# Four row tiles for the first k and v convolutions of a fused image network on eight cores

## The chip, the cores and the metric

The kernel runs on all 8 cores of one Trainium2 chip. Each core computes one of the eight images of the batch on its own; nothing passes between cores. The metric is the time of the slowest core in microseconds (us) on the device, as the median of several runs. The engines are TensorE (PE; its weight loads stand in the profile as PEld), VectorE (DVE), ScalarE (ACT), GpSimd (POOL) and SyncE (SP), which here issues the DMA transfers.

## The reference

Four residual layers follow one another, each on a group-normalised input; the change lies in the first. Cut to what matters, that layer is:

```
x = x + L0(gn(x))                        # x: 8 images, 32 channels, 128 x 128
def L0(x, q_w, q_dw, kv_w, kv_dw, ...):
    q  = dw3x3(conv1x1(x, q_w), q_dw)                # 32 -> 32 channels, then per channel
    kv = dw7x7(conv1x1(x, kv_w), kv_dw)              # 32 -> 64 channels, then per channel
    k, v = kv[:, :c], kv[:, c:]
    out = ifft2(fft2(patches8x8(q)) * fft2(patches8x8(k))).real
    return conv1x1(layer_norm(out) * v, proj_w) + proj_b
```

## The kernel before

**Layout.** The image lies in four bands of 32 rows: partition 32 g + channel holds band g. The normalised input `xn` is cut into five pieces of 8 rows per band, which overlap into the neighbours' rows as the 7x7 window wants; the first half of the image needs pieces 1, 2 and 0 and the second half adds 3 and 4. The 1x1 convolution is done with the *image* as the stationary operand: a chunk of 128 pixels (two 8x8 blocks, so 128 columns) of all four bands is loaded as weights, and a block-diagonal weight matrix `wkv` (4 copies of 16 k and 16 v channels, so 128 columns) is the moving operand. One fp32 matmul is two records in the trace, each with a weight load of its own. The result has pixels in partitions, which the depthwise convolution and the Fourier transform then contract over.

**Jobs.** `JOBS` lists window jobs by part `(half, cc)`, where `cc` is which 16 of the 32 channels: a KV job is one piece's four chunks into one PSUM bank (L640), a SIDE job the blocks at the right edge (L644), a Q job the same for q (L651). Part (0, 0) has 7 KV and SIDE jobs and 8 Q jobs, part (0, 1) again 7 KV and SIDE jobs. `JOB_BANK` deals them over banks 0 to 3; ScalarE empties each bank into `kvt` (L1034, L1038) or `qt` (L1041) and raises `win_ev`.

**Order on TensorE.** `group_norm(0)`; `make_tq` (tables for q, L600, banks 5, 6, 7, 4); all jobs of part (0, 0); `make_tk` (tables for k, L615, two fillings of the same four banks); then eight steps `patch_conv(n)`, n = 0 to 7, of the first half. A step is 64 records of L682 (k and v against the tables `tk` and `tv`, 64 columns wide, two column tiles) and 16 of L693 (q). `BETWEEN` puts the jobs of part (0, 1) behind steps 0, 1 and 2, and those of part (1, 0) behind steps 3 to 7. The second half and the three other layers follow.

**Who waits for whom in a step.** Step n writes banks 4 and 5 or 6 and 7, so its k/v matmuls wait until ScalarE has emptied step n - 2 (`k_ev`, `v_ev`: L1056, L1060), and its q matmuls until VectorE's `product(n - 2)` (L1325) is done (`spec_ready`). VectorE comes to product(0) only after `make_tk`'s eight copies (L1408) and `batch_norms` (L1236 to L1248), a chain of tiny operations on 128x1 vectors that passes once through GpSimd (L1735), which then goes on to cut the q strips of the second half (`cut_q(1)`, L1677).

**Odd windows.** Steps 0, 1, 4 and 5 read the even 8x8 blocks, steps 2, 3, 6 and 7 the odd ones. The odd array is the even one moved by 64 partitions, made by two DMAs for each piece and `cc` (L515, L518; 64 partitions x 1152 and 1148 values). SP issues them as each piece's jobs are emptied; the steps wait on `odd_land`. SP works through one list, so whatever stands behind a wait there waits too, among it `x_rows` (L523), which brings the image back in another layout for GpSimd to add a bias.

Of the kernel before, what the change touches and what calls it, by code (L numbers as in the profile page):

```python
# [7 lines left out]
ACT = mybir.ActivationFunctionType  # L8
# [3 lines left out]
P = 128  # L12
# [53 lines left out]
def window_jobs(half, cc):  # L66

    kv = [(KV, i, mg) for mg in range(2) for i in NEW_PIECES[half]]
    kv.insert(len(NEW_PIECES[half]), (SIDE, NEW_PIECES[half], None))
    return kv + [(Q, row, wg) for wg in range(NQP // NWP) for row in range(2)] if cc == 0 else kv  # L70


JOBS = [(part, job) for part in PARTS for job in window_jobs(*part)]
FIRST_JOB = {part: min(n for n, (p, _) in enumerate(JOBS) if p == part) for part in PARTS}
END_JOB = {part: 1 + max(n for n, (p, _) in enumerate(JOBS) if p == part) for part in PARTS}
N_KV = {part: sum(p == part and job[0] != Q for p, job in JOBS) for part in PARTS}
LAST_BANKS = 4, 5, 6, 7, 6
JOB_BANK = [n % WINDOW_BANKS if p != PARTS[-1] else LAST_BANKS[n - FIRST_JOB[PARTS[-1]]] for n, (p, _) in enumerate(JOBS)]
N_JOBS = len(JOBS)
# [16 lines left out]
def spread(first, end, n):  # L96

    return [(first + (end - first) * i // n, first + (end - first) * (i + 1) // n) for i in range(n)]


ODD_Q = END_JOB[1, 0] - NQP // NWP
BETWEEN = spread(FIRST_JOB[0, 1], END_JOB[0, 1], STEPS - 1) + spread(FIRST_JOB[1, 0], ODD_Q, STEPS) + [(ODD_Q, END_JOB[1, 0])]
NB = BANK // C
# [25 lines left out]
def columns(parts):  # L129
    at, out = 0, {}  # L130
    for name, n in parts:
        out[name] = (at, n)
        at += n
    return out, at
# [5 lines left out]

DATA, N_DATA = columns([("wkv", 2 * P), ("wq", P), ("proj", BLK * C), ("alpha", EXPERTS), ("ln_w", C), ("ln_b", C)]
                       + [(v, 1) for v in VECS])
# [10 lines left out]
GNB = 4  # L153
TABLE_BANKS = (5, 6, 7, 4)
K_BANKS = TABLE_BANKS + (5, 4, 6, 7)

# [10 lines left out]
def build(nc, bands_in, rows_in, data_in, const_in, late_data_in, late_const_in, ktoep_in, qtoep_in, vtab_in, experts_in, out):  # L167
    ctx = ExitStack()
    with ctx:
# [56 lines left out]
        cw["l3a"], cw["l3b"] = conv_w(l3w[:, 0:CW]), conv_w(l3w[:, CW:2 * CW])  # L226
        wkv, wq = d("wkv").rearrange("p (s n) -> p s n", s=2), d("wq")
        w3, proj = d("w3"), d("proj").rearrange("p (g o) -> p g o", g=BLK)
# [59 lines left out]
        def by_pixel(bank):  # L288
# [34 lines left out]
            sem(n) for n in ("xn_pad", "xn_act", "xn_dve", "xn_upper", "xn_lower", "xn_pool", "qs_pool", "qs_edge"))  # L323
        win_full, win_ev = sem("win_full"), sem("win_ev")
        odd_land = {part: sem("odd_land%d%d" % part) for part in PARTS}
        kv_full, q_full, k_ev, spec_ready, v_ev = (sem(n) for n in ("kv_full", "q_full", "k_ev", "spec_ready", "v_ev"))
# [91 lines left out]
        def slot(i, cc):  # L418

            return SLOTS // 2 * cc + min(i, N_PIECES - 1 - i)  # L420

        def slot_pair(half, cc, h):

            a, b = sorted((slot(2 * half + h, cc), slot(2 * half + h + 1, cc)))
            return slice(a, b + 1)
# [64 lines left out]
        def _(sp):  # L490
# [13 lines left out]
            for h, m in enumerate(MKV):  # L504
                sp.dma_start(tvv[0:m, h].rearrange("p c m -> p (c m)"), vtab_in[sum(MKV[:h]):sum(MKV[:h + 1])]).then_inc(vtab_land, 16)

            def odd_windows(part):

                for i in NEW_PIECES[part[0]]:
                    even, odd = (kvt_flat[:, slot(i, part[1]), e] for e in range(2))  # L510
                    sp.wait_ge(win_ev, piece_jobs(part, i))
                    done = 32 * NEW_PIECES[part[0]].index(i)
                    if part[0] == 1 and done:
                        sp.wait_ge(odd_land[part], done)
                    sp.dma_start(odd[0:NF], even[NF:P]).then_inc(odd_land[part], 16)  # L515
                    if part[0] == 1:
                        sp.wait_ge(odd_land[part], done + 16)
                    sp.dma_start(odd[NF:P, 0:C * NE - BLK], even[0:NF, BLK:]).then_inc(odd_land[part], 16)  # L518
# [5 lines left out]

            odd_windows((0, 0))

# [3 lines left out]
            for n in range(STEPS - 1):  # L530
                x_rows(n)
            odd_windows((0, 1))
            for n in range(STEPS - 1, CH):
# [39 lines left out]
        def _(pe):  # L573
# [30 lines left out]
            def make_tk():  # L604

                pe.wait_ge(ktoep_land, 16)
                for n in range(TK):
                    h, i = n // (TK // 2), n % (TK // 2)
                    if h == 0:
                        pe.wait_ge(tq_ev, i + 1)  # L610
                        pe.wait_ge(tq_swap, i + 1)
                    else:
                        pe.wait_ge(tk_ev, 1 + K_BANKS.index(K_BANKS[n]))
                    for c in range(BANK // P):
                        last = nc.tensor.matmul(ps[0:MKV[h], K_BANKS[n], P * c:P * (c + 1)], ktoep[h][:, BANK // P * i + c, :], basis,  # L615
                                                start=True, stop=True)
                    last.then_inc(tk_full, 1)
# [10 lines left out]
            def window_job(n):  # L628
# [3 lines left out]
                bank = ps[:, JOB_BANK[n], :]  # L632
                if jobs_in_bank(JOB_BANK[n], n):
                    pe.wait_ge(win_ev, jobs_in_bank(JOB_BANK[n], n))
# [20 lines left out]
            def windows(first, end):  # L655
                for n in range(first, end):
                    window_job(n)

            def patch_conv(n):

# [8 lines left out]
                if odd:  # L669
                    pe.wait_ge(odd_land[part], 32 * len(NEW_PIECES[half]))  # L670
                    if half == 1:
                        pe.wait_ge(odd_land[0, cc], 32 * len(NEW_PIECES[0]))
                else:
                    pe.wait_ge(win_ev, FIRST_JOB[part] + N_KV[part])
# [157 lines left out]
            pe.wait_ge(data_land, 16)  # L832
            windows(0, END_JOB[0, 0])
            make_tk()
# [183 lines left out]
        def _(act):  # L1018
# [26 lines left out]
            def windows(first, end):  # L1045
                for n in range(first, end):
                    window_job(n)

            def patch_conv(n):
                half, cc, step = STEP_ORDER[n]  # L1050
# [49 lines left out]
            for n, bank in enumerate(TABLE_BANKS):  # L1100
# [3 lines left out]
                                     ACT.Copy).then_inc(tq_swap, 1)  # L1104
            windows(0, END_JOB[0, 0])
            for n in range(2 * STEPS):
# [125 lines left out]
        def _(dve):  # L1232
# [167 lines left out]
            for n, bank in enumerate(TABLE_BANKS):  # L1400
                c0 = BANK // NF * n
                dve.wait_ge(tq_full, n + 1)
                nc.vector.tensor_copy(tqv[0:MQ, c0:c0 + BANK // NF, 0:NF], ps[0:MQ, bank, :].rearrange("p (c m) -> p c m", m=NF)).then_inc(tq_ev, 1)
            for n in range(TK):
                h, i = n // (TK // 2), n % (TK // 2)
                c0 = BANK // NF * i
                dve.wait_ge(tk_full, n + 1)
                nc.vector.tensor_copy(tkv[0:MKV[h], h, c0:c0 + BANK // NF, :].rearrange("p c m -> p (c m)"), ps[0:MKV[h], K_BANKS[n], :]  # L1408
                                      ).then_inc(tk_ev, 1)
# [627 lines left out]
```

## Time and profile before

| | |
|---|---|
| median of 3 runs | 310.52 us (310.35 to 310.74) |
| the profiled execution | 310.72 us, its slowest core's span 308.9 us |
| busy, PE / PEld / DVE / ACT / POOL | 297.3 / 202.3 / 204.7 / 146.7 / 129.5 us |
| granted TensorE clock | 0.998 to 1.000 of 2.4 GHz on all cores |

All times below are of that execution's slowest core, from the first instruction of its span. PE is the busiest engine, but a matmul's record overlaps with the next one, so what a stretch of matmuls costs is read from the start of one group to the start of the next in the chain of waits, not from the mean duration.

### The profile page before, as it was taken

How to read it: one execution, taken by the hardware profiler on the slowest of the kernel's cores; microseconds unless marked ns; L12 is line 12 of the kernel's file. 1: busy time of each engine (PE TensorE's matmuls, PEld its weight loads, DVE VectorE, ACT ScalarE, POOL GpSimd, SP SyncE). 2: the span in 40 equal slices, each digit the busy share in tenths (PEclk: the TensorE clock that was granted, in tenths of full speed). 3: DMA queues.
4: the chain of work that ended last, by engine and by line, in shares of the span. 5: the costliest groups of instructions: out<-in, count | busy, mean ns of one | idle time of the engine just before them, and what ended most of it. 6: DMA issues, size and time to landing. Idle time of an engine off the chain costs nothing.

```text
span 308.9 us, 10045 instructions; the slowest of 8 cores (307.4 to 308.9 us)
## 1 busy us (share of the span) xinstructions
PE 297.3 (96%) x4366; PEld 202.3 (65%) x4366; DVE 204.7 (66%) x385; ACT 146.7 (47%) x275; POOL 129.5 (42%) x171
## 2 busy tenths in 40 slices
PE   8989999999999998899999999999999999899995
PEld 3589999999599893767873423335433334478694
DVE  2650568244696679785107809966999799897565
ACT  1076159788568582476342045200875300474841
POOL 2091077574943467273001052000900485692463
PEclk9999999999999999999999999999999999999999
DMA  6999603933343009304420004700036200037633
GB/s 177 287 332 317 163 2 107 230 111 103 77 117 82 4 2 284 79 4 96 98 67 2 0 0 97 177 11 0 3 78 142 65 0 2 2 80 183 161 137 138
DMA packets 11212, 31.04 MB, mean 100 GB/s; under 512 B 1856, under 2 KB 3392, under 8 KB 10592
## 3 DMA queue, kind: packets, MB, share of 16 engines
q1 hardware_dynamic: 11120, 30.27, 36.7%
q8 instruction: 34, 0.56, 0.8%
q0 software_dynamic: 48, 0.13, 0.1%
q14 instruction: 10, 0.08, 0.1%
HBM read 12.92 MB, written 2.10 MB: 49 GB/s over the span
## 4 chain that ended last, share of the span: by engine, by line
PE 69%; DVE 13%; issue 6%; DMA 4%; ACT 2%; SPq 2%; POOL 2%; POOLq 0%; ACTq 0%; DVEq 0%
PE ps L767 21%; PE ps L682 10%; PE ps L782 7%; PE ps L640 6%; PE ps L651 5%; PE ps L806 4%; DMA arena<-q_toeplitz 3%; DVE xs L1553 3%; PE ps L615 2%; PE ps L698 2%; PE ps L706 2%; DVE xs L1562 1%; PE ps L900 1%; PE ps L693 1%; PE ps L792 1%
## 5 line engine op out<-in xcount | busy, mean ns | idle before, releaser
L767 PE MATMUL ps<-arena 128*32 128x512 f32 (+3 forms) x840 | 84.4, 556 | 0.4 <-DMA arena<-arena 0.3
L767 PEld LDWEIGHTS ps<-arena 128*32 128x32 f32 x840 | 32.0, 108 | 50.2 <-issue 47.2
L682 PE MATMUL ps<-arena,tv 128*64 128x64 f32 x512 | 33.0, 223 | 0.0
L682 PE MATMUL ps<-arena,tk 128*64 128x64 f32 x512 | 33.0, 223 | 0.0
L682 PEld LDWEIGHTS ps<-arena,tk 128*64 128x64 f32 x512 | 31.2, 138 | 1.5 <-issue 0.4
L682 PEld LDWEIGHTS ps<-arena,tv 128*64 128x64 f32 x512 | 31.3, 138 | 1.1 <-issue 1.1
L1056 ACT ACTIVATE arena<-ps 64x512 f32<-64x512 f32 (+1 forms) x40 | 23.5, 588 | 17.4 <-PE ps L682 16.9
L1325 DVE TENSOR_TENSOR arena<-ps,arena 64x256 f32<-64x256 f32 x32 | 13.5, 422 | 15.7 <-ACT arena L1056 15.4
L1794 POOL TENSOR_TENSOR xs<-xs,arena 128x256 f32<-128x256 f32 x16 | 13.9, 897 | 22.6 <-DVE xs L1553 22.6
L577 PE MATMUL ps<-tk 128*128 128x512 f32 (+1 forms) x42 | 21.6, 652 | 1.5 <-DVE tk L1381 1.5
L1027 ACT ACTIVATE arena<-xs,small 128x512 f32<-128x512 f32 (+2 forms) x18 | 12.1, 756 | 22.1 <-DVE small L1291 22.1
L1652 POOL TENSOR_TENSOR small<-small,const 128x1 f32<-128x1 f32 x4 | 2.2, 562 | 48.0 <-DVE small L1287 48.0
L806 PE MATMUL ps<-arena,tq 128*32 128x256 f32 (+1 forms) x256 | 22.0, 380 | 0.0
L806 PE MATMUL ps<-arena,l3w 128*32 128x256 f32 (+1 forms) x256 | 22.0, 380 | 0.0
L782 PE MATMUL ps<-arena 128*32 128x192 f32 (+4 forms) x432 | 20.6, 352 | 0.4 <-DVE arena L1301 0.4
L640 PE MATMUL ps<-data,arena 128*128 128x128 f32 x160 | 20.4, 279 | 0.4 <-ACT arena L1038 0.4
L1706 POOL TENSOR_TENSOR arena<-arena,data 128x256 f32<-128x256 f32 x16 | 11.6, 724 | 21.5 <-ACT arena L1060 21.5
L640 PEld LDWEIGHTS ps<-data,arena 128*128 128x128 f32 x160 | 18.7, 192 | 1.7 <-issue 0.8
L782 PEld LDWEIGHTS ps<-arena 128*32 128x32 f32 x432 | 16.3, 111 | 5.1 <-issue 1.2
L1195 ACT ACTIVATE arena<-xs,small 128x512 f32<-128x512 f32 (+2 forms) x9 | 6.5, 759 | 23.4 <-DVE small L1291 23.4
L1829 POOL TENSOR_TENSOR arena<-arena 128x512 f32<-128x512 f32 x8 | 9.8, 1236 | 14.0 <-ACT arena L1228 14.0
L1670 POOL TENSOR_SCALAR arena<-xs,small 64x512 f32<-64x512 f32 (+2 forms) x18 | 15.1, 852 | 0.7 <-DVE small L1291 0.6
(174 smaller groups left out, 606.5 us busy)
## 6 DMA issues: line engine op xcount, KB each, us to landing
arena<-arena SPq DMA_DIRECT2D x32, 132.0 KB, 2.4
arena<-arena SPq DMA_DIRECT2D x16, 196.0 KB, 3.0
arena<-arena SPq DMA_DIRECT2D x10, 288.0 KB, 5.0
arena<-arena SPq DMA_DIRECT2D x10, 287.0 KB, 5.1
arena<-k_toeplitz SPq DMA_DIRECT2D x1, 2048.0 KB, 16.4
tv<-v_table SPq DMA_DIRECT2D x2, 1024.0 KB, 21.2
xs<-x_rows SPq DMA_DIRECT2D x8, 256.0 KB, 3.7
arena<-arena SPq DMA_DIRECT2D x16, 119.0 KB, 2.3
```

Of the source, the lines that this page charges most:

```text
L577: nc.tensor.matmul(ps[:, bank, 0:cols], rows[:, 0:P], rows[:, 0:cols], start=True, stop=True)
L640: last = nc.tensor.matmul(bank.rearrange("p (c j g) -> p c j g", j=WJ, g=BLK)[:, :, m, :], xn_flat[:, i, at:at + P], wkv[:, cc], start=Tru ...
L651: last = nc.tensor.matmul(bank[0:MQ].rearrange("p (c j g) -> p c j g", j=WJ, g=BLK)[:, :, m, :], qs[:, j, y0:y0 + WINQ, :].rearrange("p y ...
L682: last = nc.tensor.matmul(ps[NF * v:NF * (v + 1), b, c:BANK:NCH], t[:, h, ch0 + c, :], kvt[:, slot_pair(half, cc, h), odd, v, ch0 - CC * c ...
L767: last = nc.tensor.matmul(ps[C * r:C * (r + 1), n if bank is None else bank, W * q.start:W * q.stop], w[:, r, dx, :], buf[:, q0 + q.start: ...
L782: last = nc.tensor.matmul(o, w[:, r, dx, :], eighths(buf[:, q0 + q.start:q0 + q.stop, x0:x0 + W])[:, :, :, s0:s1], start=(dx == 0), stop=( ...
L806: last = nc.tensor.matmul(ps[C * r:C * (r + 1), bank, W * q.start + par:W * q.stop:2], table, buf[:, q0 + q.start:q0 + q.stop, x0:x0 + W - ...
L1027: nc.scalar.activation(nin[0][:, q0:q1, LEFT:LEFT + W], xq[:, q0:q1, :], ACT.Identity, bias=nmr, scale=rstd).then_inc(nin_a, 1)
L1056: last = nc.scalar.activation(spec[to:to + p1 - p0, :, sub, ch0:ch0 + NCH], bank[p0:p1], ACT.Copy)
L1325: last = nc.vector.tensor_tensor(part, bank[NF * s:NF * (s + 1)], part, ALU.mult)
L1670: nc.gpsimd.tensor_scalar(nin[1][0:64, q0:q1, LEFT:LEFT + W], xq[0:64, q0:q1, :], rstd[0:64, :], nmr[0:64, :], ALU.mult, ALU.add).then_inc ...
L1794: last = nc.gpsimd.tensor_tensor(x, x, e[:, :, 2 * par:2 * par + W // 2], ALU.add)
```

## The change

For the first half, the KV and SIDE jobs of both `cc` are taken out of `JOBS` and replaced by four "first jobs", one for each of the pieces 1, 2 and 0 and one for the sides. A first job gives each band its own matmul: 32 partitions of one chunk (32x128) are the weights, and `wkv_rows`, the plain 32x64 matrix of all k and v channels, repeated for each band, moves. The four bands stand at partitions 0, 32, 64 and 96, so they are four row tiles of the array, and band g writes bank g (0 to 3). A filling holds a whole piece for both halves of the channels, 512 values per partition in each of four banks. ScalarE empties banks 0 and 1, VectorE banks 2 and 3, two instructions each; of the sides, VectorE empties all in three. The Q jobs move to the table banks 5, 6, 7, 4 and stand two behind each first job. The odd windows of the first half become six DMAs of two slots each, issued when all four first jobs are emptied. The packed weights grow by 64 columns.

```
-            windows(0, END_JOB[0, 0])
+            for n in range(len(FIRST_KV)):
+                first_job(n)
+                windows(2 * n, 2 * n + 2)
             make_tk()
...
+            def first_job(n):
+                if n:
+                    pe.wait_ge(first_ev_dve, n)
+                    pe.wait_ge(first_ev_act, n)
+                kind, i = FIRST_KV[n]
+                if kind == KV:
+                    xn_ready(i)
+                    blocks = [(i, m) for m in range(NM)]
+                else:
+                    blocks = [(piece, NM) for piece in sorted(NEW_PIECES[0])]
+                for at, (piece, m) in enumerate(blocks):
+                    for g in range(BLK):
+                        last = nc.tensor.matmul(ps[:, g, 2 * C * at:2 * C * (at + 1)], xn_flat[C * g:C * (g + 1), piece, P * m:P * (m + 1)],
+                                                wkv_rows[C * g:C * (g + 1), :], start=True, stop=True)
+                last.then_inc(first_full, 1)
...
+                act.wait_ge(first_full, n + 1)
+                for cc in range(2):
+                    last = nc.scalar.activation(first_windows(FIRST_KV[n][1], cc, 0), first_banks(cc, 0), ACT.Copy)
...
+                dve.wait_ge(first_full, n + 1)
+                if kind == KV:
+                    for cc in range(2):
+                        last = nc.vector.tensor_copy(first_windows(i, cc, BLK // 2), first_banks(cc, BLK // 2))
...
+                sp.wait_ge(first_ev_dve, len(FIRST_KV))
+                sp.wait_ge(first_ev_act, len(NEW_PIECES[0]))
+                for at, i in enumerate(NEW_PIECES[0]):
...
+                    sp.dma_start(odd[0:NF], even[NF:P]).then_inc(odd_land[0, 0], 16)
+                    sp.dma_start(odd[NF:P, :, 0:C * NE - BLK], even[0:NF, :, BLK:]).then_inc(odd_land[0, 0], 16)
```

On TensorE, between `make_tq` (first row) and `make_tk` (last row), before:

```order
L600 MATMUL ps<-arena 100x128 x16
L640 MATMUL ps<-data,arena 128x32x4 x12
L644 MATMUL ps<-data,arena 128x128 x3
L640 MATMUL ps<-data,arena 128x32x4 x12
L651 MATMUL ps<-data,arena 100x32x4 x32
L615 MATMUL ps<-arena 128x128 x32
```

And of the change, where L706 is the first jobs, L685 the Q jobs and L646 `make_tk`:

```order
L632 MATMUL ps<-arena 100x128 x16
L706 MATMUL ps<-data,arena 128x64 x32
L685 MATMUL ps<-data,arena 100x32x4 x8
L706 MATMUL ps<-data,arena 128x64 x32
L685 MATMUL ps<-data,arena 100x32x4 x8
L706 MATMUL ps<-data,arena 128x64 x32
L685 MATMUL ps<-data,arena 100x32x4 x8
L706 MATMUL ps<-data,arena 128x64 x12
L685 MATMUL ps<-data,arena 100x32x4 x8
L646 MATMUL ps<-arena 128x128 x32
```

So 27 k and v matmuls become 108 narrower ones, in four groups among the Q jobs; the 27 of part (0, 1), which stood behind steps 0 to 2, are gone.

On ScalarE, from the q tables' second copies (L1103) to the end of step 3's copies, before:

```order
L1103 ACTIVATE tq<-ps 100x8x32 x4
L1034 ACTIVATE arena<-ps 128x32x16 x3
L1038 ACTIVATE arena<-ps 128x32x4 x3
L1034 ACTIVATE arena<-ps 128x32x16 x3
L1041 ACTIVATE arena<-ps 100x32x16 x8
L1056 ACTIVATE arena<-ps 64x2x32x8
...
L1034 ACTIVATE arena<-ps 128x32x16 x2
...
L1034 ACTIVATE arena<-ps 128x32x16
L1038 ACTIVATE arena<-ps 128x32x4 x3
...
L1034 ACTIVATE arena<-ps 128x32x16 x3
```

And of the change (L1109 empties a first job, L1097 is the Q jobs' L1041, L1119 and L1123 are L1056 and L1060):

```order
L1166 ACTIVATE tq<-ps 100x8x32 x4
L1109 ACTIVATE arena<-ps 128x32x8x2 x2
L1097 ACTIVATE arena<-ps 100x32x16 x2
L1109 ACTIVATE arena<-ps 128x32x8x2 x2
L1097 ACTIVATE arena<-ps 100x32x16 x2
L1109 ACTIVATE arena<-ps 128x32x8x2 x2
L1097 ACTIVATE arena<-ps 100x32x16 x4
L1119 ACTIVATE arena<-ps 64x2x32x8
L1119 ACTIVATE arena<-ps 32x2x32x8 x2
L1123 ACTIVATE arena<-ps 64x32x8 x2
```

Behind the last row the same three rows follow for steps 1, 2 and 3 with nothing between them. VectorE gets the six copies of first jobs and three of sides between `make_tq`'s copies and `make_tk`'s.

In SP's list, the windows of the first half and `x_rows`, before:

```order
L505 DMA tv<-v_table 128x2048 x2
L515 DMA arena<-arena 64x1152 [waits win_ev]
L518 DMA arena<-arena 64x1148
...
L523 DMA xs<-x_rows 128x512 [waits qs_edge,kv_full,xn_act,xn_dve]
L523 DMA xs<-x_rows 128x512 [waits kv_full] x2
...
L523 DMA xs<-x_rows 128x512 [waits kv_full] x5
```

The pair L515, L518 stands three times ahead of `x_rows` and three times between its third and fourth. Of the change:

```order
L528 DMA tv<-v_table 128x2048 x2
L537 DMA arena<-arena 64x2x1152 [waits first_ev_act,first_ev_dve]
L538 DMA arena<-arena 64x2x1148
L537 DMA arena<-arena 64x2x1152
...
L556 DMA xs<-x_rows 128x512 [waits qs_edge,kv_full,xn_act,xn_dve]
L556 DMA xs<-x_rows 128x512 [waits kv_full] x7
```

The pair without a wait stands twice. All of the first half's odd windows now stand ahead of `x_rows`, behind one wait for the last first job.

## Rows read from the trace of the kernel before

**Rows 1.** The page: busy time of the span, and the granted clock by slice.

```profile
PE 297.3 (96%) x4366; PEld 202.3 (65%) x4366; DVE 204.7 (66%) x385; ACT 146.7 (47%) x275; POOL 129.5 (42%) x171
PEclk9999999999999999999999999999999999999999
```

**Rows 2.** The chain of waits, 18 to 57 us: start, us to the next piece, what.

```profile
18.92 2.68 PE ps L640 x24
...
24.95 6.99 PE ps L651 x64
31.94 7.30 PE ps L615 x64
39.24 2.02 PE ps L682 x64
41.25 0.47 PE ps L693 x16
41.72 1.98 PE ps L640 x16
...
53.34 2.02 PE ps L682 x64
55.35 0.47 PE ps L693 x16
55.82 1.98 PE ps L640 x16
```

**Rows 3.** The chain of waits, later, where steps and four-tile matmuls follow without a change.

```profile
89.09 1.87 PE ps L682 x64
...
98.67 1.88 PE ps L756 x64
```

**Rows 4.** PEld groups by shape: weight loads, partitions x columns, mean ns.

```profile
L682 PEld LDWEIGHTS ps<-arena,tk 128*64 128x64 f32 x512 | 31.2, 138 | 1.5 <-issue 0.4
L640 PEld LDWEIGHTS ps<-data,arena 128*128 128x128 f32 x160 | 18.7, 192 | 1.7 <-issue 0.8 <-ACT arena L1038 0.6
```

**Rows 5.** The timeline of ScalarE and VectorE: start, us for all, form, count, [idle before].

```profile
24.99 0.60 ACT L1034 ACTIVATE arena<-ps 128x512 f32<-128x512 f32 x1 [0.29 <-PE ps L640]
...
43.91 1.09 ACT L1034 ACTIVATE arena<-ps 128x512 f32<-128x512 f32 x2
...
33.76 0.69 DVE L1408 COPY tk<-ps 128x512 f32<-128x512 f32 x1 [0.20 <-PE ps L615]
...
100.69 1.28 DVE L1368 TENSOR_TENSOR xs<-ps,xs 128x512 f32<-128x512 f32 x2
```

**Rows 6.** The timeline of VectorE and GpSimd around `batch_norms` and the first products.

```profile
39.88 0.33 DVE L1236 TENSOR_SCALAR small<-data 128x1 f32<-128x1 f32 x4
...
43.12 3.23 DVE L1242 TENSOR_TENSOR small<-data 128x1 f32<-128x1 f32 x2
...
48.00 3.48 DVE L1325 TENSOR_TENSOR arena<-ps,arena 64x256 f32<-64x256 f32 x8
...
42.47 3.88 POOL L1677 TENSOR_SCALAR arena<-xs,small 128x162 f32<-128x162 f32 x3
```

**Rows 7.** The timeline of SP: its first issue of an odd window for part (0, 1).

```profile
53.24 0.47 SPq L515 DMA_DIRECT2D arena<-arena  x1
```

**Rows 8.** Stretches of 1 us, all engines; last three columns: clock, DMA share, GB/s.

```profile
31.00:32.00 1.00, 1.00 (x12) 1.00 (x11) 0.00 (x0) 0.62 (x2) 0.00 (x0) 1.00 1.07 252
...
53.00:54.00 1.00, 1.00 (x27) 0.88 (x28) 0.61 (x2) 1.00 (x3) 1.00 (x3) 1.00 0.02 6
54.00:55.00 1.00, 1.00 (x42) 1.00 (x38) 0.00 (x0) 0.19 (x1) 1.00 (x2) 1.00 0.69 152
55.00:56.00 1.00, 1.00 (x30) 0.93 (x27) 0.00 (x0) 0.59 (x1) 0.55 (x1) 1.00 1.00 198
...
60.00:61.00 1.00, 1.00 (x17) 0.93 (x14) 0.00 (x0) 0.99 (x2) 0.95 (x1) 1.00 1.04 230
```

**Rows 9.** PE's waits, longest first: us in total, times, longest.

```profile
PE ps L577 <- DVE tk L1381: 1.5, 1, 1.5
```

## Prediction of what the change does to the time

> **What bounds the kernel now.** The page comes first: TensorE is busy for 297.3 of 308.9 us and its granted clock is full in every slice [rows 1]. Busy time alone proves nothing, since matmul records overlap, so I read the chain of waits next. Between 18.92 and 55.82 us it holds TensorE and nothing else [rows 2]: the first k and v jobs take 24.95 - 18.92 = 6.03 us (54 records), q's jobs 6.99 us, `make_tk` 7.30 us, and then step follows step, with 2.02 us for k and v, 0.47 us for q, and the jobs of part (0, 1) between. In this stretch a microsecond that TensorE saves is a microsecond of the kernel, until another engine becomes the last to be ready. So I look at what the steps wait for, which today is ready in time: VectorE's timeline, where product(0) starts at 48.00 us [rows 6], and the DMA of the odd windows [rows 7, 8].
>
> **What the change costs ahead of `make_tk`.** It issues 108 matmuls, 216 records, of 128 weight columns and 64 moving columns on four row tiles. No row shows a row tile. The nearest are the column tiles: L682 (two tiles, 64 moving columns) goes at 1.87 / 64 = 29 ns per record and L756 (four tiles, 128 moving columns) at 1.88 / 64 = 29 ns [rows 3]. A weight load grows with its columns, 138 ns for 64 and 192 ns for 128 [rows 4], that is 0.84 ns per column, so 128 columns need 108 ns; four tiles that load side by side then give 27 ns per record. I take 29 ns: 216 x 29 = 6.3 us, where the old 54 records took 6.03 us. The bounds: if only the moving columns counted, four tiles would go twice as fast as L682's two, 14.6 ns, 3.2 us; if the loads went one after another, each at the old pace of 2.68 / 24 = 112 ns [rows 2], 24.1 us.
>
> Each group of row-tiled matmuls is an excursion from whole-array matmuls and back. Today's excursion the other way shows its price: 16 records of L640 between two steps take 1.98 us, where 16 x 112 ns are 1.79 us, and the step behind takes 2.02 us, where a step behind a step takes 1.87 us [rows 2, 3]. That is 0.34 us for one, and 1.4 us for four. From below it is nothing.
>
> Emptying: after a first job ScalarE has two copies of 512 values (1.09 us, 0.29 us after the matmul) and VectorE two (1.28 us, as two L1368 take, 0.20 us after) [rows 5]. Behind them TensorE has two q jobs, a quarter of 6.99 us, and the excursion, 2.1 us in all, which covers 1.5 us. The copies step from bank to bank at each element, which no row shows; were they twice as long, VectorE would need 2.8 us, and three waits of 0.7 us would cost 2.1 us. I take none. ScalarE has six such copies where it had nine instructions, and VectorE was idle here, so neither is late for `make_tk`. The 64 further columns of weights (33 KB) I cost at nothing; they are wanted at 18.92 us, and at the 252 GB/s of [rows 8] they are 0.1 us if nothing covers them.
>
> So `make_tk` and all behind it start later by 6.3 + 1.4 - 6.0 = **1.7 us**.
>
> **What it saves behind `make_tk`.** Take the steps as they would run with the first at 39.24 us, and add the 1.7 us at the end. Step 0 ends at 41.7, step 1 (1.87 + 0.47) at 44.1 us. Step 2's k and v matmuls could follow, but its q matmuls wait for product(0). VectorE starts `batch_norms` at 39.88 us, right behind `make_tk`'s last copy, is held in L1242 for 3.23 us (it comes free at 46.35 us, exactly when GpSimd's `cut_q(1)` ends), and starts product(0) at 48.00 us; eight products' instructions take 3.48 us, so four end at 49.74 us [rows 6]. Nothing in that chain is changed, and it hangs on `make_tk` as the steps do. So step 2's q starts at 49.7 and ends at 50.2, step 3 ends at 52.6 us, its own q just behind product(1) (51.5 us). Before, step 3 ended at 55.35 + 0.47 = 55.82 us [rows 2]. The saving is **3.2 us**; TensorE's own work has shrunk by 7 us there, and nearly 4 of them turn into a wait for VectorE.
>
> **The odd windows** must be there when step 2's k and v matmuls start, by 47.9 us (1.87 us ahead of the q matmuls) if they are to cost nothing; by the real clock 49.5. The last first job ends at 18.92 + 6.3 + 5.2 (six q jobs) + 1.2 (excursions) = 31.7 us, VectorE's three copies of 256 values end 1.5 us later (0.43 us each, by L1325 [rows 6]), and data flows about 1 us after SP's issue (issued at 53.24, the engines busy from 54 [rows 7, 8]): 34.2 us. Six DMAs carry 3 x 64 x 2 x (1152 + 1148) x 4 bytes = 3.5 MB. The transfers within the chip run at 198 to 252 GB/s with the DMA engines full [rows 8], at 235 GB/s in 15.0 us: they land at 49.2 us, 0.3 us in time. At 252 GB/s it is 48.2 us; at 198 GB/s 52.0 us, and the kernel loses 2.5 us. I take nothing, knowing that it is close. `x_rows` now waits behind these issues, but GpSimd, which wants it, has gaps in these steps.
>
> **The sum:** 310.72 (the profiled execution, 0.2 above the median) + 1.7 - 3.2 = 309.2 us, so against the median 310.5 about **309.0 us**. Behind step 3 both kernels have the same work, and TensorE is again the one that is waited for.
>
> **A rule that speaks against the change.** For one full-array matmul the kernel now loads four sets of weights, and the load grows with columns [rows 4]. The Trainium skill, in "TensorE: Matmul & The Clock Gate", section "LDWEIGHTS (loading the stationary operand)", says that the load's time goes with its columns and not with the contraction, so that 32x128 costs what 128x128 costs; no run so far shows a 32-row load. By it, loads that don't overlap would give the upper bound above, 24.1 us.
>
> **Rivals.**
> 1. *The row tiles overlap only in part.* The saving is gone when a record costs (6.03 + 3.2 - 1.4) / 216 = 36 ns. For it: fp32 puts two loads of 108 ns one after the other on the same tile before the next tile's turn, and no row has loads as long beside moving parts as short. Against it: L756 and L682 keep all their tiles busy. If two tiles run at a time, 56 ns: 12.1 us, so 6.1 + 1.4 - 3.2 = 4.3 us slower, 314.8 us. One at a time: 24.1 us, 327 us. Three in effect, 37 ns: 8.0 us, no change, 310.6 us. On the last the same page, section "Measured speedup vs the span model", reports 3.07 times for four row tiles with long moving operands.
> 2. *The odd windows come late, or the clock falls.* TensorE would stand from the end of step 1 (44.1 + 1.7 = 45.8 us) to 49.2 us; its longest wait today is 1.5 us [rows 9], so no row shows how the clock takes 3.4 us. The same page's section "HAM oscillation" says that idle stretches put the clock back to its lower level, 1.2 GHz. At half speed steps 2 and 3 (4.7 us) lose 2 to 4 us, though part of that lies in the wait for product(0); late windows cost up to 2.5 us. Together 310 to 312 us.
> 3. *It gains more.* No price for excursions gives 307.6 us; row tiles at 14.6 ns another 3.1 us less.
> 4. *The copies from alternating banks are slow:* 2.1 us, 311.1 us.
>
> **How the numbers follow.** My forecast 0.45 (308.2 to 309.8 us by the roundings of the pace and of the odd windows); rival 1 0.17 (two tiles or fewer 0.12, the middle case 0.05); rival 2 0.19; rival 3 0.13; rival 4 0.06. The range 307.0 to 312.0 us leaves out the wide case of rival 3 and the bad ones of rival 1, some 0.18. A measurement tells about 0.2%, 0.6 us, from no change. Faster than 309.9 us are the forecast, rival 3 and little of rival 2: 0.60. Within 309.9 to 311.1 us lie half of rival 2 and most of rival 4: 0.18. Slower: 0.22.
>
> **What would show it.** In the changed kernel's chain of waits: four groups of L706 that take 1.9, 1.9, 1.9 and 0.7 us, with no wait for L1109 or L1474/L1477 ahead of them; `make_tk` starting 1.7 us later; steps 0 and 1 side by side at 2.3 to 2.5 us; step 2's q matmuls waiting for L1391, and its k and v matmuls for the odd DMA about 3.4 us; clock 1.0 there; step 3 ending 1.5 us earlier than before. It is wrong if L706 takes over 36 ns per record, if DMA and not VectorE ends step 2's wait, or if the lead of step 3 is lost again before the second layer.

## The result and the profile after

The changed kernel takes 316.03 us (median of 4 runs), the kernel before 310.63 us in the same comparison. The ratio is 1.0163 [1.0146, 1.018]: slower by about 5 us, where 309.0 us and a gain were forecast. (The ratios, here and below, leave out disturbed runs, which the medians still hold.)

The page comes first: busy times, and the granted clock in 40 slices.

```profile
PE 294.7 (94%) x4474; PEld 195.6 (62%) x4474; DVE 207.5 (66%) x394; ACT 141.9 (45%) x263; POOL 129.4 (41%) x171
PEclk9999995799999999999999999999999999999999
```

TensorE is busy for 2.6 us less than in [rows 1], and the kernel is longer: it waits more. And the clock, full in every slice before, now dips in two slices, 47 to 63 us. The chain of waits goes through the same place (start, us to the next piece, what). L706 are the first jobs, L685 the Q jobs, L736 and L747 a step's k/v and q matmuls, L537 and L538 SP's issues of the odd windows:

```profile
21.24 1.96 PE ps L685 x16
23.20 1.94 PE ps L706 x64
25.14 1.92 PE ps L685 x16
...
30.93 0.87 PE ps L706 x24
...
41.41 11.58 DMA arena<-arena
52.99 0.14 issue
53.13 3.68 PE ps L736 x64
56.81 0.85 PE ps L747 x16
57.67 2.30 PE ps L736 x64
59.97 0.47 PE ps L747 x16
60.44 1.98 PE ps L674 x16
```

Where [rows 2] had TensorE alone, the chain now leaves it at 32 us and runs over SP's queue and the odd windows' DMA. Step 2's k/v matmuls start at 53.13 us, and steps 2 and 3 take 3.68 + 0.85 + 2.30 + 0.47 = 7.3 us, where a step pair at the full clock takes 2.02 + 0.47 + 1.87 + 0.47 = 4.83 us. (On the eight cores these two steps take 6.4 to 7.3 us.) Step 3 ends at 60.44 us, against 55.82 us in [rows 2]: 4.6 us later, which is also the difference of the two spans (313.5 and 308.9 us).

TensorE's timeline (start, us for the group, form, [idle before and who ended it]) gives the pieces of these 4.6 us:

```profile
18.34 2.01 PE L706 MATMUL ps<-data,arena 32*128 32x64 f32 x64
21.24 1.96 PE L685 MATMUL ps<-data,arena 128*100 128x128 f32 x16 [0.88 <-POOL arena L1756]
...
33.51 7.46 PE L646 MATMUL ps<-arena 128*128 128x128 f32 x64
...
53.13 0.34 PE L736 MATMUL ps<-arena,tk 128*64 128x64 f32 x1 [7.33 <-DMA arena<-arena]
```

TensorE had finished step 1 at 53.13 - 7.33 = 45.80 us, so step 0 began at 45.80 - 4.83 = 40.97 us, 1.7 us later than the 39.24 us of [rows 2]. From there to the end of step 3 there were 55.82 - 39.24 = 16.6 us before and are 9.7 us of work at the full clock now. The account: 1.7 later, 6.9 less work, 7.3 of waiting, 7.3 - 4.8 = 2.5 for the clock: 1.7 - 6.9 + 7.3 + 2.5 = 4.6 us.

The stretches of 1 us show the wait and the clock (busy time with counts of PE, PEld, DVE, ACT, POOL; clock; DMA share; GB/s):

```profile
34.00:35.00 1.00, 1.00 (x12) 1.00 (x11) 0.39 (x1) 0.31 (x1) 0.00 (x0) 1.00 0.78 157
...
48.00:49.00 1.00, 0.00 (x0) 0.00 (x0) 0.99 (x6) 0.22 (x1) 0.86 (x3) 0.63 0.91 211
49.00:50.00 1.00, 0.00 (x0) 0.00 (x0) 0.97 (x3) 0.00 (x0) 1.00 (x3) 0.50 1.09 216
...
56.00:57.00 1.00, 1.00 (x25) 1.00 (x23) 0.00 (x0) 0.15 (x1) 0.00 (x0) 0.50 0.00 0
...
58.00:59.00 1.00, 1.00 (x32) 1.00 (x31) 0.27 (x1) 0.96 (x3) 0.00 (x0) 0.75 0.76 225
```

The engine stands from 45.8 us; in the slice from 48 us the granted clock goes from 2.4 to 1.2 GHz, and it is back only in the slice from 58 us, behind 5 us of steps at half the clock (25 records in a slice where 42 fit). The DMA engines are full all along, at about 217 GB/s from 34 to 52 us. The Trainium skill, "TensorE: Matmul & The Clock Gate", section "HAM oscillation", describes this picture, a matmul loop that waits for a DMA and goes on with a cold clock; the trace agrees, with 0.50 in the slice from 49 us.

SP's queue shows what the DMA engines were given (start, us, what): the first of the six issues of odd windows, and the first `x_rows`, some of which were under way beside the last of them.

```profile
32.94 0.70 SPq L537 DMA_DIRECT2D arena<-arena  x1
...
48.49 20.33 SPq L556 DMA_DIRECT2D xs<-x_rows  x6
```

And the new copies on VectorE and ScalarE:

```profile
25.21 1.29 DVE L1474 COPY arena<-ps 128x512 f32<-128x512 f32 x2 [3.50 <-PE ps L706]
...
25.21 1.17 ACT L1109 ACTIVATE arena<-ps 128x512 f32<-128x512 f32 x2 [1.38 <-PE ps L706]
```

Both engines wait for the first jobs and not the other way round. One more wait of TensorE is new (us in total, times, longest): the closing matmuls of the first half (L760, at 83 us) wait for the last Q jobs' copies, where the kernel before has no wait.

```profile
PE ps L760 <- ACT arena L1097: 0.8, 1, 0.8
```

### The profile page after: what moved, and what is told of

Read it like the earlier page. It is cut to its first block, busy times and chain, and to the rows that moved or that the text cites. A ratio compares the mean times of both kernels' runs of the same rounds, so it can differ in the third digit from the quotient of the medians.

```text
span 313.5 us, 10254 instructions; the slowest of 8 cores (311.6 to 313.5 us)
## 1 busy us (share of the span) xinstructions
PE 294.7 (94%) x4474; PEld 195.6 (62%) x4474; DVE 207.5 (66%) x394; ACT 141.9 (45%) x263; POOL 129.4 (41%) x171
## 4 chain that ended last, share of the span: by engine, by line
PE 67%; DVE 9%; issue 8%; POOL 4%; DMA 4%; ACT 3%; SPq 3%; POOLq 0%; ACTq 0%; DVEq 0%
PE ps L821 21%; PE ps L736 9%; PE ps L860 8%; PE ps L836 7%; DMA arena<-arena 4%; DVE xs L1628 3%; PE ps L685 3%; PE ps L674 2%; PE ps L983 2%; PE ps L752 2%; PE ps L846 2%; PE ps L760 2%; POOL arena L1752 2%; PE ps L706 2%; DVE xs L1637 1%
## 5 line engine op out<-in xcount | busy, mean ns | idle before, releaser
L821 PEld LDWEIGHTS ps<-arena 128*32 128x32 f32 x840 | 31.7, 108 | 50.3 <-issue 47.3
L736 PE MATMUL ps<-arena,tk 128*64 128x64 f32 x512 | 35.0, 230 | 7.3 <-DMA arena<-arena 7.3
L736 PEld LDWEIGHTS ps<-arena,tk 128*64 128x64 f32 x512 | 33.3, 145 | 8.6 <-issue 7.8
L736 PE MATMUL ps<-arena,tv 128*64 128x64 f32 x512 | 35.0, 230 | 0.0
L1119 ACT ACTIVATE arena<-ps 64x512 f32<-64x512 f32 (+1 forms) x40 | 23.5, 588 | 24.3 <-PE ps L736 23.8
L736 PEld LDWEIGHTS ps<-arena,tv 128*64 128x64 f32 x512 | 33.3, 145 | 1.1 <-issue 1.1
L609 PE MATMUL ps<-tk 128*128 128x512 f32 (+1 forms) x42 | 22.5, 675 | 1.5 <-DVE tk L1447 1.5
L836 PEld LDWEIGHTS ps<-arena 128*32 128x32 f32 x432 | 14.9, 111 | 6.4 <-issue 1.1
L685 PE MATMUL ps<-data,arena 128*100 128x128 f32 x128 | 15.6, 276 | 0.9 <-POOL arena L1756 0.9
L685 PEld LDWEIGHTS ps<-data,arena 128*100 128x100 f32 x128 | 14.2, 167 | 1.3 <-DVE tq L1469 1.0
```

The lines of the kernel that those rows point to most:

```text
L609: nc.tensor.matmul(ps[:, bank, 0:cols], rows[:, 0:P], rows[:, 0:cols], start=True, stop=True)
L685: last = nc.tensor.matmul(bank[0:MQ].rearrange("p (c j g) -> p c j g", j=WJ, g=BLK)[:, :, m, :], qs[:, j, y0:y0 + WINQ, :].rearrange("p y ...
L736: last = nc.tensor.matmul(ps[NF * v:NF * (v + 1), b, c:BANK:NCH], t[:, h, ch0 + c, :], kvt[:, slot_pair(half, cc, h), odd, v, ch0 - CC * c ...
L821: last = nc.tensor.matmul(ps[C * r:C * (r + 1), n if bank is None else bank, W * q.start:W * q.stop], w[:, r, dx, :], buf[:, q0 + q.start: ...
L836: last = nc.tensor.matmul(o, w[:, r, dx, :], eighths(buf[:, q0 + q.start:q0 + q.stop, x0:x0 + W])[:, :, :, s0:s1], start=(dx == 0), stop=( ...
L1119: last = nc.scalar.activation(spec[to:to + p1 - p0, :, sub, ch0:ch0 + NCH], bank[p0:p1], ACT.Copy)
```

## The experiments

The theory after the result: the odd windows land too late because all 3.5 MB, both `cc`, are in one batch ahead of step 2, which needs only the half for `cc` 0; the wait then also costs the clock. Rivals: the waiting itself is harmless and something else in the steps is slow; `x_rows` in the same queues makes them late; or the next producer, VectorE's product(0), would have held step 2 to nearly the same time. Each ratio is to the kernel before, run beside it. Inserted lines move the numbers: L737 and L738 below are the changed kernel's L736.

**1. Keep TensorE at work during the wait** (16 matmuls whose results nothing reads).

```
+                if n == 2:
+                    keep_warm(0, 16)
                 if odd:
                     pe.wait_ge(odd_land[0, 0], 32 * len(NEW_PIECES[0]))
```

> Sixteen extra matmuls of 512 columns on table data stand ahead of step 2's wait for the odd windows (their results are not used). At 0.43 us each they fill 6.8 of the 7.3 us for which TensorE stands there. Theory: the wait itself stays, as the odd windows land at the same 53.0 us, but the granted clock stays at 1.0, so step 2 takes 1.9 instead of 3.7 us for k and v, 0.5 instead of 0.85 for q, and step 3 1.9 instead of 2.3: 2.6 us less, about 313.4 us. Rival (the clock falls for something else than standing, such as the row-tiled matmuls before it): clock 0.5 again around 50 us, 316 us.

Measured: 319.99 us, ratio 1.030 [1.0274, 1.0326]. The chain of waits, core 6:

```profile
45.91 13.94 PE ps L609 x32
59.85 2.02 PE ps L738 x64
...
62.33 1.87 PE ps L738 x64
```

I had mis-sized the filler: one matmul of 512 fp32 columns takes 13.94 / 16 = 0.87 us, so it overran the wait by 59.85 - 53.13 = 6.7 us. The chain shows the clock's part all the same: with the engine at work steps 2 and 3 take 4.83 us, not 7.3. The 2.5 us are the clock's. The time agrees: 6.7 - 2.5 = 4.2 us more than the changed kernel, and the ratios differ by 1.4%, 4.3 us.

**2. `x_rows` behind the odd windows.**

```
             first_odd_windows()
 
+            sp.wait_ge(odd_land[0, 0], 32 * len(NEW_PIECES[0]))
             sp.wait_ge(xn_dve, 2)
```

> SP also waits until the odd windows have landed before it issues the image rows (the first two went out at 48.5 us, 0.52 MB). Theory: the transfers share the DMA engines, so the odd windows land 2.4 us earlier (0.52 MB at 217 GB/s), at 50.6 us; TensorE stands 4.8 us and the clock still falls: about 313.6 us. Rival (the transfers are served in the order of their issue, and the odd windows alone need until 53 us): no change, 316 us.

Measured: 314.63 us, 1.0144 [1.0104, 1.0184]. The chain of its slowest core and its stretches of 1 us:

```profile
51.83 0.14 issue
51.96 3.68 PE ps L737 x64
```

```profile
49.00:50.00 1.00, 0.00 (x0) 0.00 (x0) 0.96 (x3) 0.00 (x0) 1.00 (x2) 1.00 0.95 193
50.00:51.00 1.00, 0.00 (x0) 0.00 (x0) 0.97 (x3) 0.00 (x0) 0.71 (x2) 0.63 0.16 37
51.00:52.00 1.00, 0.04 (x2) 0.07 (x3) 0.58 (x2) 0.00 (x0) 0.00 (x0) 0.50 0.01 5
```

Without `x_rows` beside them the odd windows end the wait at 51.83 us on this core, core 3, where it was 52.99 on core 6 of the changed kernel: 1.2 us. Cores differ; in the mean of all eight the wait ends at 51.5 instead of 52.3 us, so the shared queues cost 0.8 us, not the whole delay. The times alone do not show it: this ratio's interval overlaps the changed kernel's. Nearly all of the data is through at about 50.2 us (DMA share 0.16 in the slice from 50). The last few data packets come one by one until 51.1 us (in the DMA view), and the wait ends 0.7 us behind the last. The clock falls all the same, and step 2's k/v matmuls take the same 3.68 us. So the delay of 52.99 - 49.2 = 3.8 us against the forecast is 1.0 of rate (219 GB/s for 3.5 MB from 34.2 us, where I took 235), 1.6 from the end of the full stretch to the end of the wait, and 1.2 of `x_rows` (between these two cores).

**3. Split the odd windows by consumer**: six DMAs for `cc` 0, then six for `cc` 1; steps 2 and 3 wait for theirs alone.

```
-            def first_odd_windows():
+            def first_odd_windows(cc):
...
+                for i in NEW_PIECES[0]:
+                    even, odd = (kvt_flat[:, slot(i, cc), e] for e in range(2))
+                    sp.dma_start(odd[0:NF], even[NF:P]).then_inc(odd_land[0, cc], 16)
+                    sp.dma_start(odd[NF:P, 0:C * NE - BLK], even[0:NF, BLK:]).then_inc(odd_land[0, cc], 16)
...
-            first_odd_windows()
+            first_odd_windows(0)
+            first_odd_windows(1)
...
-                    pe.wait_ge(odd_land[0, 0], 32 * len(NEW_PIECES[0]))
+                    pe.wait_ge(odd_land[0, cc], 32 * len(NEW_PIECES[0]))
```

> The odd windows go out per half of the channels: first the six transfers for steps 2 and 3 (1.77 MB), then the six for steps 6 and 7; each step waits for its own. Theory: the first six land at about 42.5 us (34.0 + 1.77 MB at 217 GB/s), ahead of the end of step 1 at 45.8, so step 2's k and v follow at once, its q waits for product(0) until 50.2 us, the clock stays at 1.0 and step 3 ends at 53 instead of 60.4 us: about 308.7 us. Rival A (VectorE's chain does not hold step 2): step 3 ends at 50.5, 306 us. Rival B (the loss lies in the row tiles ahead of the tables for k): 315 us or more.

Measured: 311.11 us, 1.0016 [0.9995, 1.0038]. The wait for the DMA is gone, and with it nearly all of the loss: the rivals that lay it elsewhere fall. But it is not the gain expected. The chain of core 6:

```profile
45.55 1.04 PE ps L736 x31
46.59 3.94 issue
50.53 1.98 PE ps L736 x33
```

On every core TensorE stops in the middle of step 2's k/v matmuls, always behind the 31st record, for 1.2 to 3.9 us, and the waits name "issue": no semaphore is waited for there. On three cores it stops again behind the 14th record of step 3's q matmuls, for 0.3 to 1.1 us. And on four cores the clock falls as well. On core 6, the slowest, the rest of steps 2 and 3 takes 2.4 us longer for it than on core 7, whose clock holds (1.98 us for the 33 records above, 1.16 there; step 3's k/v matmuls 3.10 and 1.87 us).

The DMA view of core 6 from 47 to 48 us, and of the kernel before from 42 to 43 us (packets, MB, share of 16 engines), hold a packet of instructions each, the only one of its queue between 40 and 48 us:

```profile
q8 instruction: 1, 0.02, 8.4%
```

```profile
q8 instruction: 1, 0.02, 8.2%
```

Before, it starts at 42.8 us; here, with the queues full, at 47.8 us, and the matmuls go on 2.7 us after that. The other cores agree: here and in experiment 8 the packet starts anywhere from 43.9 to 47.8 us, and on all 16 cores the matmuls go on 2.5 to 3.0 us behind its start. The earliest packet, at 43.9 us on core 1, goes with the shortest stop (TensorE's timeline, the first record behind the stop):

```profile
46.82 0.22 PE L736 MATMUL ps<-arena,tv 128*64 128x64 f32 x1 [1.24 <-issue]
```

The second stops, here and in experiment 8, end 2.3 to 2.6 us behind the start of the next packet. That TensorE's next instructions are late behind the odd windows fits all this; experiments 6 to 8 come back to it. The Trainium skill, "Runtime: NRT & Kernel Launch", section "Instruction fetch mechanics", says that each sequencer fetches its instructions in blocks of 16 KiB through a DMA queue of its own, mostly hidden; the packets' 0.02 MB agree, the 1.2 to 3.9 us are not hidden.

**4. Take the other late producer away**, in the changed kernel as it is: `batch_norms` starts before VectorE's first copies, and its part behind GpSimd stands behind them.

```
+            dve.wait_ge(data_land, 16)
+            batch_norms()
             for n, (kind, i) in enumerate(FIRST_KV):
                 dve.wait_ge(first_full, n + 1)
...
                 last.then_inc(first_ev_dve, 1)
+            batch_norms_rest()
             for n in range(TK):
...
-            dve.wait_ge(data_land, 16)
-            batch_norms()
             for n in range(2 * STEPS):
                 product(n)
```

> The tiny batch norm operations of VectorE move ahead of and behind the first jobs' copies, so that product(0) can start with step 0's q, at about 45 instead of 48.4 us. Theory: step 2 waits for the odd windows until 53.0 us, long after product(0) in either kernel, so nothing changes: 316 us. Rival (VectorE's chain is what holds step 2): 3 us less, 313 us.

Measured: 315.24 us, 1.0157 [1.0132, 1.0183]. product(0) now starts right behind ScalarE's copies (VectorE's timeline), and TensorE's wait is what it was (waits):

```profile
44.91 1.73 DVE L1394 TENSOR_TENSOR arena<-ps,arena 64x256 f32<-64x256 f32 x4 [3.22 <-ACT arena L1119]
```

```profile
PE ps L736 <- DMA arena<-arena: 7.1, 1, 7.1
```

As long as the DMA is last, VectorE doesn't matter.

**5. Half the filler**, 8 matmuls in place of 16, which is 7 us, about the wait.

> As the run with sixteen extra matmuls ahead of step 2's wait, with eight: those took 0.87 us each, twice what was reckoned, so eight take 7.0 us and fit into the 7.3 us in which TensorE stands. Theory: the odd windows land at 53 us as before, the clock stays at 1.0, and steps 2 and 3 take the 4.8 us that they took behind the sixteen, instead of 7.3: about 313.5 us. Rival (the clock is of no matter for the total): 316 us.

Measured: 314.3 us, 1.0083 [1.0056, 1.011]. The chain of core 5:

```profile
44.98 7.08 PE ps L609 x16
52.06 2.07 PE ps L738 x64
...
54.59 1.87 PE ps L738 x64
```

No wait and a full clock, in these steps on every core: the half of the ratio's loss that goes, 0.8% or 2.5 us, is what the fallen clock had cost. The other half is the standing, though in this execution not all of it is this wait's. Its slowest core is core 7 (312.8 us; the others 310.2 to 311.2), which starts step 0 two us late: its clock fell at the end of another wait, that of the Q jobs for GpSimd's strips at 21 us (stretch of 1 us, clock 0.50):

```profile
22.00:23.00 1.00, 1.00 (x6) 1.00 (x6) 0.00 (x0) 0.02 (x1) 1.00 (x3) 0.50 0.85 295
```

**6. Split, and the second half later**: experiment 3 with the six DMAs for `cc` 1 behind the third `x_rows`, so that the queues are free while step 2 begins.

```
             for n in range(STEPS - 1):
                 x_rows(n)
+            first_odd_windows(1)
             for n in range(STEPS - 1, CH):
```

> As the split run, but the six transfers for steps 6 and 7 go out behind the third x_rows, as they did in the kernel before. Two things differ in the DMA engines: they are nearly idle from about 43 to 48 us, when TensorE stood in the middle of step 2 after 31 of 64 records for 2.4 to 3.9 us on most cores. Theory: there TensorE had no further instructions because their fetch lay behind the odd windows in the DMA engines, so now step 2's k and v run through by 47.5 us, its q waits for product(0) until about 50.0, step 3 ends at 53: about 308.5 us. Rival (the stop has another cause, at this place of the program): the stop after 31 records stays, 311 us as in the split run.

Measured: 310.71 us, 0.9995 [0.998, 1.0011]. The stop behind record 31 is gone on all cores. In its place, on all cores, stands the wait that the prediction had put first:

```profile
PE ps L747 <- DVE arena L1391: 2.5, 1, 2.5
```

And the clock falls behind this short wait too, here on core 7, which stood to 50.1 us and was at work again:

```profile
51.00:52.00 1.00, 1.00 (x32) 1.00 (x30) 0.95 (x3) 0.00 (x0) 0.00 (x0) 0.69 0.80 154
52.00:53.00 1.00, 1.00 (x26) 1.00 (x23) 0.97 (x3) 0.00 (x0) 0.00 (x0) 0.50 0.89 291
```

Step 3's k/v matmuls take 2.7 to 3.2 us on six of the eight cores, and 1.87 on two. (The expectation of experiment 9 says seven; it is six.)

**7. Experiments 6 and 4 together.**

> The same with VectorE's batch norm operations ahead of and behind the first jobs' copies, so product(0) starts at about 45 us. Theory: nothing holds step 2 any more, step 3 ends at 50.5 us, 5 us ahead of the kernel before: about 305.5 us. Rival (the lead is lost in the steps behind, or VectorE's chain was not the limit): 308.5 us as the run without this.

Measured: **306.71 us, 0.9858 [0.9839, 0.9876]**. This version beats both kernels. The chain of core 2 holds TensorE from step to step (but for 0.05 us of issue):

```profile
45.18 2.01 PE ps L736 x64
...
47.71 2.09 PE ps L736 x64
...
50.26 1.98 PE ps L674 x16
```

Step 3 ends at 50.26 us here and at 50.57 us on core 1, the slowest, 5.3 to 5.6 us before the 55.82 of [rows 2]: about the 6.9 us less work less the 1.7 us that `make_tk` is later. On core 1 some 0.5 us of this lead go again behind step 3 (304.2 - 50.57 = 253.6 us, before 308.9 - 55.82 = 253.1); the new wait of L760, 0.8 us, stands there in this kernel too.

**8. Experiments 3 and 4 together**: `batch_norms` early, the DMA queues full.

> The split run, with the transfers for steps 6 and 7 directly behind those for steps 2 and 3, and the batch norm operations early. Theory: DMA engines are full until 48 us, so the stop after 31 records of step 2 stays (2.4 to 3.9 us) and the kernel is slower than the one with late transfers and early batch norm by that: about 308.5 us. Rival (the stop came from VectorE's chain): no stop, 305.5 us.

Measured: 310.83 us, 0.9991 [0.9967, 1.0014]. The stop is there again on every core, for 1.2 to 2.7 us (chain, core 5), so it has nothing to do with VectorE:

```profile
45.55 1.04 PE ps L736 x31
46.59 2.73 issue
```

Experiments 3, 6, 7 and 8 make a square:

| | `batch_norms` late | early |
|---|---|---|
| odd windows in two halves, queues full | 311.11 us (stop of 1.2 to 3.9 us) | 310.83 us (stop of 1.2 to 2.7 us) |
| second half later, queues free | 310.71 us (wait for product(0), 2.5 us) | 306.71 us |

Either edit alone gives nothing; the two together 4 us. Two things were ready too late at nearly the same time, and each hid the other. The packet of instructions starts at 41.7 to 43.2 us on the cores of the two kernels below, without the stop, and at 43.9 to 47.8 us in the two above, with it. That it is this packet that TensorE waits for is inferred from the times; no kernel here moves it by itself.

**9. Two filler matmuls in the wait of experiment 6**, between step 2's k/v and q matmuls.

```
                 last.then_inc(kv_full, 1)
+                if n == 2:
+                    keep_warm(0, 2)
                 if n >= 2:
                     pe.wait_ge(spec_ready, n - 1)
```

> As the run with the later six transfers behind the third x_rows, with two extra matmuls of 512 columns (0.87 us each, results not used) between step 2's k and v and its q, where TensorE stood 2.5 us for product(0) and where the clock then fell on seven of eight cores, so that step 3's k and v took 3.1 instead of 1.9 us. Theory: with 1.7 of the 2.5 us filled the clock stays, step 3 is 1.3 to 1.6 us shorter: about 309.2 us. Rival (the clock falls for something else, or the steps behind take the difference up): 310.7 us.

Measured: 310.4 us, 1.0005 [0.9976, 1.0034]: not to be told from experiment 6. In the trace the clock holds on every core (mean 0.997 to 1.000, where experiment 6 had 0.992 to 1.000) and step 3 is short again, yet core 1, the slowest, stops once more for "issue" in a later step, while `cc` 1's odd windows fill the queues; it goes on at 60.62 us, 2.8 us behind the start of an instruction packet:

```profile
50.94 1.87 PE ps L736 x64
...
59.76 0.86 issue
```

The eight spans of the profiled execution are 306.8 us in the mean, 0.8 us shorter than experiment 6's 307.6; in the time it isn't resolved.

**10. The kernel before with `batch_norms` early.** The rival: experiment 7 gains by that edit alone, and the row tiles by nothing.

> The kernel before with VectorE's batch norm operations ahead of the copies for the k tables, and nothing else changed. Theory: there the steps are paced by TensorE and product(0) is in time, so the early batch norm alone is worth nothing: 310.6 us, and the 4 us of the changed kernel with late transfers and early batch norm need the row tiles' shorter work. Rival (the early batch norm is a gain of its own): 307 to 309 us.

Measured: 310.85 us, 1.0009 [0.9996, 1.0022]. Alone it is worth nothing, so the 1.4% of experiment 7 need the row tiles.

## Why the prediction was wrong

**The step that failed** is the one on the odd windows: "they land at 49.2 us, 0.3 us in time ... I take nothing, knowing that it is close." The wait ended at 53.0 us. By the forecast step 2's k/v matmuls could start as late as 49.5 us, and step 3 was to end at 52.6 + 1.7 = 54.3 us; they started at 53.13 and it ended at 60.44 us. The 6.1 us between are 3.6 of late windows and 2.5 of the clock, and they make up the error: the profiled execution took 315.38 us, the sum was 309.2. Three things were mis-sized in the term, all on the same side: the rate (1.0 us; 219 GB/s in experiment 2, not 235), the end of the batch (1.6 us from the end of the full stretch over the last packets to the end of the wait, where I stopped at the bytes), and `x_rows`, which I had looked at only for who waits for it, and which takes 0.8 to 1.2 us of the same queues. The prediction had named this sign of being wrong: DMA and not VectorE ends step 2's wait.

**Rival 2 was the mechanism, priced too low.** It named late windows and a falling clock, and gave 310 to 312 us, though its own two terms in full reach 309.0 + 2.5 + 4 = 315.5. "Up to 2.5 us" for late windows, from the lowest rate of [rows 8], were 3.6. For the clock "2 to 4 us, though part of that lies in the wait for product(0)" were 2.5 on the slowest core (experiments 1 and 5), and none of it was hidden: with the windows at 53 us product(0), begun at 48.4 us, was long done when the slow steps ran. So the two terms add in full, and the one that makes the wait longer also takes the cover from the other.

**What held.** (a) The row tiles. Groups of 64 and 24 records take 1.94 and 0.87 us, so one more record costs (1.94 - 0.87) / 40 = 26.8 ns; forecast were 27 by the loads and 29 taken. Against 112 ns per whole-array record [rows 2] that is 4.2 times as fast; the Trainium skill, "TensorE: Matmul & The Clock Gate", section "Measured speedup vs the span model", has 3.07 times for four row tiles with long moving operands, and the measurement decides here. Rival 1 is out. (b) The excursions: 0.87 - 24 x 26.8 ns = 0.23 us in, and 1.92 - 16 x 109 ns = 0.18 us in the Q jobs behind, 0.4 us where 0.34 was forecast. (c) The copies: 1.29 and 1.17 us for two, covered, no wait on them; rival 4 is out. (d) Step 0 later by 1.7 us, but with luck. What I had counted came to 1.3 us: from the first k and v job to step 0 TensorE's timeline has 39.17 - 18.76 = 20.4 us before and 40.91 - 18.34 = 22.6 us now, of which 0.9 is a wait that I missed. The first Q job wants GpSimd's strips, which are ready at 21.1 us; it ran at 24.95 us before [rows 2] and comes up at 20.4 now. Against that the tables ahead of the first jobs ended 0.4 us earlier in this execution (18.34 against 18.76 us). (e) product(0) as the next to be late: shown by experiment 6, with the 2.5 us wait, and by experiment 7, which removes it for 4 us. The wait is shorter than the nearly 4 us forecast, as VectorE's chain did not move with `make_tk` in full: product(0) starts at 48.43 us in the changed kernel, not at 48.00 + 1.7.

**What else was missed.** "Behind step 3 both kernels have the same work" left out that the Q jobs of the second half are dealt to other banks now, and L760 waits 0.8 us for their copies (that the banks are why was only argued). It did not show in the time: behind step 3 both kernels take 253.1 us. That step 2 would stop in full DMA queues, as it seems for its instructions (experiments 3 and 8), was on no list, but it decides nothing in the changed kernel, where TensorE stands at that time anyway.

## What to carry to other kernels

When a change joins transfers into one batch, count the bytes that now stand ahead of the first consumer, and end the sum at the landing as the waiting engine sees it, with all that shares the queues; split the batch by who needs it first. When an engine gets faster, list every producer that it will overtake, with the time at which each is ready: here there were three within a few us of each other (odd windows, instructions by all signs, product(0)), and the gain came only with all three out of the way. And a stand of a few us can cost the clock on top, so a wait on TensorE is to be priced with the steps behind it at half the clock.

## What the runs showed of the hardware

- With the DMA queues full TensorE stopped without waiting for any semaphore: 1.2 to 3.9 us in the middle of a group of matmuls on all 16 cores of experiments 3 and 8, and 0.9 us on one core of 9. Each stop ended 2.3 to 3.0 us behind the start of an instruction packet; that the packet is the cause is inferred.
- The granted clock fell in stands of different length: in the slice from 48 us in the changed kernel, which stood from 45.8 us, and in the slice from 50 us in experiment 2, which stood from 45.5 us (0.63 in both). After a stand of only 2.5 us it fell on six of eight cores in experiment 6, on each of them when matmuls were already running again.
- Copies that change between two PSUM banks at each element cost about what contiguous reads do: two of 512 took 1.29 us on VectorE, where two adds took 1.28 [rows 5], and 1.17 us on ScalarE, where two contiguous copies took 1.09.
- VectorE's tiny operations of `batch_norms` that took 3.35 us for four beside GpSimd's strips (L1306, changed kernel) take 0.36 us in experiment 4, where GpSimd is idle meanwhile. The Trainium skill, "SBUF — State Buffer", section "Who interferes with whom", says that a VectorE instruction with two inputs in SBUF contends with GpSimd's reads; this trace agrees.
